# A spectral convolution block on one core: 1x1 chunks, taps, middle rows and column reads put at other places in the order

## What was changed

`A` chunks 4 and 5 move one column group later. The middle rows' even sums come after unit P1 of chunk 6, in place of P0 of chunk 7. Centre taps are written after chunks 1, 3, 5 and 7, in place of 2, 4, 6 and 7, and the taps of the lower row wait for the chunk below when they need it. Four taps run after column group 0; the taps left for the T1 stage are 4, all at its first group, where before they were 6 over three groups. `cols` is read ahead of the write of columns, and both first D4 stand ahead of the first E0.

```diff
--- before.py
+++ after.py
@@ -24,11 +24,12 @@
 CONV_ROWS = 16
 NCONV = S // CONV_ROWS
 CONV_OPS = len(TAPS) * 2
-CONV_EARLY = {("D2", 1): 4, ("D2", 2): 2, ("D2", 3): 3, ("D2", 4): 5, ("D2", 5): 2, ("D2", 6): 2, ("D2", 7): 2, ("A", 6): 5, ("A", 7): 3}
-CONV_PER_POST = [1, 2] + [1, 3] * 6 + [2, 1]
-ROW_TAPS = [3, 2, 1]
+CONV_EARLY = {("D2", 0): 4, ("D2", 1): 4, ("D2", 2): 2, ("D2", 3): 4, ("D2", 4): 2, ("D2", 5): 3, ("D2", 6): 2, ("D2", 7): 1, ("A", 6): 5, ("A", 7): 4}
+CONV_PER_POST = [1, 2] + [1, 3] * 6 + [1, 1]
+ROW_TAPS = 4
 LEAD_TAPS = {3: 3, 4: 3, 5: 3, 6: 3, 7: 3}
 MIDDLE = NCONV - 1
+LOWEST = sum(t // 3 < 2 for t in TAPS) * 2
 PSLOTS = 3
 NST = 4
 SLOT_FREE = ("G", "G2", "E0", "E1")
@@ -140,14 +141,14 @@
             order.append(("G2", 0))
         if g >= 1:
             order.append(("D3", g - 1))
-        if g in (0, 1, 2, 4):
-            reduce_next({0: 2, 1: 3, 2: 4, 4: 5}[g])
+        if g in (0, 1, 3, 5):
+            reduce_next({0: 2, 1: 3, 3: 4, 5: 5}[g])
         if g == 6:
             order.append(("W", 0))
     order += [("D2", 7), ("D3", 6), ("D3", 7)]
     reduce_next(6)
     reduce_next(7)
-    order += [("E0", 0), ("D4", 0), ("D4", 1), ("E1", 0), ("P0", 0), ("P1", 0)]
+    order += [("D4", 0), ("D4", 1), ("E0", 0), ("E1", 0), ("P0", 0), ("P1", 0)]
     for i in range(1, NG):
         order += [("E0", i), ("E1", i)]
         if i + 1 < NG:
@@ -451,13 +452,13 @@
                 next_x(3)
                 next_x(4)
                 for g in range(NG):
-                    if g >= 1:
-                        write_columns(g - 1, b, last)
                     if g + 2 < NG:
                         wait_filled(sp, ("D2", g), b, last)
                         read_tiles(cols, columns, g + 2, cols_full)
-                    if 1 <= g < 4:
-                        next_x(g + 4)
+                    if g >= 1:
+                        write_columns(g - 1, b, last)
+                    if g in (1, 2, 4):
+                        next_x({1: 5, 2: 6, 4: 7}[g])
                 write_columns(NG - 1, b, last)
                 wait_written(WR_PER, b)
                 read_tiles(back, spectra, 0, back_full)
@@ -887,9 +888,9 @@
                         if i + 1 < NCH:
                             split_high(i + 1, 1)
                         pad_chunk(i, k)
-                        if i in (2, 4, 6, 7):
+                        if i % 2 == 1:
                             wait_emptied(act, ("A", i), b)
-                            centre({2: 0, 4: 1, 6: 2, 7: 3}[i])
+                            centre(i // 2)
                     elif kind == "D2":
 
                         wait(u)
@@ -967,14 +968,14 @@
                 nc.vector.tensor_tensor(fxl[:, tiles, :], xs[:, k % 2, tiles, :], fxh[:, tiles, :].bitcast(F32),
                                         ALU.subtract).then_inc(x_low, 1)
 
-            def conv_step(n, base, centre_base, chunks=None):
+            def conv_step(n, base, centre_base, below):
+
 
                 j, tap, t = n // CONV_OPS, TAPS[n % CONV_OPS // CT], n % CT
                 if n % CONV_OPS == 0:
                     dve.wait_ge(centred, CT * (j + 1) + centre_base)
-                    if chunks is not None:
-                        c = min(2 * j + 2, NCH - 1)
-                        dve.wait_ge(emptied[c % PSLOTS], c // PSLOTS + 1)
+                if n % CONV_OPS == LOWEST and j < NCONV - 1:
+                    below(2 * j + 2)
                 if n >= CT:
                     dve.wait_ge(tapped, n - CT + 1 + base)
                 nc.vector.scalar_tensor_tensor(out=conv_out(t, j), in0=conv_view(t, j, tap),
@@ -1002,26 +1003,32 @@
                 for blk in range(CT):
                     even_sum(blk, b)
 
+            def below_lead(k):
+
+                dve.wait_ge(emptied[k % PSLOTS], k // PSLOTS + 1)
+
             lead = 0
             for k in range(NCH):
                 for half in range(2):
                     split_low(k, half, 2 * k + half + 1)
                 for _ in range(LEAD_TAPS.get(k, 0)):
-                    conv_step(lead, 0, 0, chunks=True)
+                    conv_step(lead, 0, 0, below_lead)
                     lead += 1
             for n in range(lead, CONV_OPS * MIDDLE):
-                conv_step(n, 0, 0, chunks=True)
+                conv_step(n, 0, 0, below_lead)
             middle_rows(0)
-            for n in range(CONV_OPS * MIDDLE, CONV_OPS * NCONV - sum(ROW_TAPS)):
-                conv_step(n, 0, 0, chunks=True)
+            for n in range(CONV_OPS * MIDDLE, CONV_OPS * NCONV - ROW_TAPS):
+                conv_step(n, 0, 0, below_lead)
 
             def batch(b, last):
                 wait = lambda u: wait_filled(dve, u, b, last)
                 count = [0]
-                row_tap = [CONV_OPS * NCONV - sum(ROW_TAPS)]
                 conv_base = CONV_OPS * NCONV * (b + 1)
                 centre_base = CT * NCONV * (b + 1)
                 early = [0]
+
+                def below(k):
+                    wait_emptied(dve, ("A", k), b)
 
                 def step(ins, name=None, wait_for=True):
 
@@ -1048,7 +1055,7 @@
 
                     if not last:
                         for _ in range(CONV_EARLY.get(u, 0)):
-                            conv_step(early[0], conv_base, centre_base)
+                            conv_step(early[0], conv_base, centre_base, below)
                             early[0] += 1
 
                 for u in (order_last if last else order):
@@ -1057,12 +1064,11 @@
                         continue
                     k = slot(u, last)
                     if kind == "T1":
+                        if i == 0:
+                            for n in range(CONV_OPS * NCONV - ROW_TAPS, CONV_OPS * NCONV):
+                                conv_step(n, CONV_OPS * NCONV * b, CT * NCONV * b, below)
                         if i in (1, 2):
                             even_low(i - 1)
-                        if i < len(ROW_TAPS):
-                            for _ in range(ROW_TAPS[i]):
-                                conv_step(row_tap[0], CONV_OPS * NCONV * b, CT * NCONV * b)
-                                row_tap[0] += 1
                         if i == 3:
                             dve.wait_ge(relu_done, NCONV * CT * (b + 1))
                             dve.wait_ge(wrapped, 2 * (b + 1))
@@ -1177,8 +1183,8 @@
                         if not last:
                             p = 2 * i + half
                             for n in range(conv_before(p), conv_before(p + 1)):
-                                conv_step(n, conv_base, centre_base)
-                            if p == 2 * NCH - 2:
+                                conv_step(n, conv_base, centre_base, below)
+                            if p == 2 * NCH - 3:
                                 middle_rows(b + 1)
                 assert count[0] == SMALL_PER, count
                 assert last or early[0] == sum(CONV_EARLY.values())
```

## The program it belongs to

```python
xr = jnp.einsum('bchw,oc->bohw', x, reduce_w) + reduce_b[:, None, None]
xr = lax.conv_general_dilated(xr, dw_w, (1, 1), 'SAME', feature_group_count=MID, ...)
xr = xr + dw_b[:, None, None]
xr = jax.nn.relu((xr - bn_mean[:, None, None]) * inv[:, None, None] + bn_beta[:, None, None])
fft_feat = jnp.fft.fft2(xr, norm='ortho')
qkv = fft_feat.reshape(Bsz, HEADS, MID // HEADS, HWn)
qn = qkv / jnp.maximum(nrm, NORM_EPS)
attn = jax.nn.softmax((jnp.einsum('bhcn,bhdn->bhcd', qn, qn) * temperature).real, axis=-1)
out = jnp.fft.ifft2(jnp.einsum('bhcd,bhdn->bhcn', attn, qkv.real), norm='ortho').real
gated = g[:, :, None, None] * xr      # g: two small layers on the mean of xr
fwm = jnp.fft.ifft2(fft_feat * jnp.fft.fft2(gated)).real
y = jnp.einsum('bchw,oc->bohw', jnp.concatenate([out, fwm], axis=1), post_w) + post_b[:, None, None] + x
```

## Where the time went without the edit

| what | value |
|---|---|
| median time | 3595.88 us |
| the profiled execution: its time / its span | 3597.24 us / 3595.4 us |
| TensorE matmul (PE) busy | 3174.6 us, 88% |
| VectorE (DVE) busy | 2722.2 us, 76% |
| ScalarE (ACT) busy | 2018.8 us, 56% |
| chain that ended last | DVE 45%, PE 38%, ACT 9%, issue 7%, DMA 1% |
| mean granted TensorE clock | 0.954 |

### Profiler output for the unedited kernel

One profiled execution on the slowest core, in us unless ns is written; L12 is line 12 of the kernel. 1 busy time (PEld: TensorE's weight loads), 2 busy tenths in 40 slices (PEclk: granted clock), 3 DMA queues, 4 the chain that ended last, 5 costly groups with the idle time before them and its releaser, 6 DMA issues.

```text
span 3595.4 us, 45734 instructions
## 1 busy us (share of the span) xinstructions
PE 3174.6 (88%) x17184; PEld 2326.8 (65%) x17184; DVE 2722.2 (76%) x3305; ACT 2018.8 (56%) x3251; POOL 450.1 (13%) x264
## 2 busy tenths in 40 slices
PE   5598998989989899898998989899898998989979
PEld 4357576675866658576575766758666585665738
DVE  6679686896868878687796868968688786877933
ACT  4554746556465564755647465564655647556452
POOL 0002020020201103011020200202012030110202
PEclk9799999999999999999999999999999999999989
DMA  4256565565655666566565655656556665565656
GB/s 142 84 179 217 182 199 176 180 206 191 208 185 190 185 208 194 187 198 193 173 222 188 196 179 182 205 183 212 175 185 191 207 199 182 190 190 193 198 171 199
DMA packets 539355, 676.38 MB, mean 188 GB/s; under 512 B 46944, under 2 KB 440320, under 8 KB 539136
## 3 DMA queue, kind: packets, MB, share of 16 engines
q1 hardware_dynamic: 539136, 673.46, 59.0%
HBM read 404.90 MB, written 268.44 MB: 187 GB/s over the span
## 4 chain that ended last, share of the span: by engine, by line
DVE 45%; PE 38%; ACT 9%; issue 7%; DMA 1%; SPq 0%; DVEq 0%; ACTq 0%
PE pslot L529 26%; DVE xr L980 25%; DVE xs L1172 7%; PE pslot L725 3%; DVE fxl L967 3%; PE pgram L692 2%; DVE Z L1105 2%; DVE fxl L1158 2%; DVE Z L1107 2%; PE pslot L610 1%; ACT fxh L748 1%; PE pslot L572 1%; ACT staged L859 1%; DVE el L1038 1%; PE pslot L592 1%
## 5 line engine op out<-in xcount | busy, mean ns | idle before, releaser
L980 DVE SCALAR_TENSOR_TENSOR xr<-padded,dw_sb,xr 128x1024 f32<-128x1024 f32 x1024 | 1433.5, 1450 | 1.5
L514 POOL TENSOR_TENSOR xs<-xs,turned 128x512 f32<-128x512 f32 (+1 forms) x256 | 448.8, 1756 | 3136.4 <-ACT turned L836 3115.1
L967 DVE TENSOR_TENSOR fxl<-xs,fxh 128x1024 fp32r<-128x1024 f32 x256 | 307.8, 1222 | 274.1 <-ACT fxh L748 273.9
L748 ACT ACTIVATE fxh<-xs 128x1024 fp32r<-128x1024 f32 x256 | 269.3, 1058 | 347.2 <-PE pslot L529 347.2
L835 ACT ACTIVATE turned<-pslot 128x504 f32<-128x504 f32 (+1 forms) x256 | 148.0, 578 | 543.6 <-PE pslot L529 543.6
L529 PE MATMUL pslot<-fxh,wrh 128*128 128x512 f32 x1024 | 418.2, 408 | 22.9 <-DVE fxl L967 22.8
L1172 DVE SCALAR_TENSOR_TENSOR xs<-pslot,po_b,xs 128x512 f32<-128x512 f32 x512 | 359.2, 742 | 104.2 <-PE pslot L529 104.2
L529 PE MATMUL pslot<-fxh,pwh 128*128 128x512 f32 x1024 | 415.3, 406 | 0.0
L529 PE MATMUL pslot<-fxl,pwh 128*128 128x512 f32 x1024 | 405.4, 396 | 0.0
L529 PE MATMUL pslot<-fxl,wrh 128*128 128x512 f32 x1024 | 405.3, 396 | 0.0
L529 PE MATMUL pslot<-fxh,wrl 128*128 128x512 f32 x1024 | 404.9, 395 | 0.0
(11 more groups left out here) (104 smaller groups left out, 5089.1 us busy)
## 6 DMA issues: line engine op xcount, KB each, us to landing
xs<-in_x SPq DMA_DIRECT2D x128, 1024.0 KB, 7.0
xs<-in_x SPq DMA_DIRECT2D x480, 256.0 KB, 4.0
out_y<-xs SPq DMA_DIRECT2D x480, 256.0 KB, 2.8
rows_to_columns<-staged SPq DMA_DIRECT2D x256, 256.0 KB, 3.7
cols<-rows_to_columns SPq DMA_DIRECT2D x128, 512.0 KB, 4.8
columns_to_rows<-staged SPq DMA_DIRECT2D x128, 512.0 KB, 3.3
pix<-columns_to_rows SPq DMA_DIRECT2D x128, 512.0 KB, 4.8
xs<-in_x SPq DMA_DIRECT2D x32, 192.0 KB, 4.8
```

What stands on the lines that cost most here:

```text
L514: nc.gpsimd.tensor_tensor(own, own, turned[:, half, :, 0:S * n], ALU.add).then_inc(even_in[half][i % 2], 1)
L748: nc.scalar.activation(fxh[:, tiles, :], xs[:, k % 2, tiles, :], ACT.Copy).then_inc(x_high, 1)
L967: nc.vector.tensor_tensor(fxl[:, tiles, :], xs[:, k % 2, tiles, :], fxh[:, tiles, :].bitcast(F32), ALU.subtract).then_inc(x_low, 1)
L980: nc.vector.scalar_tensor_tensor(out=conv_out(t, j), in0=conv_view(t, j, tap), scalar=dw_sb[:, t, tap:tap + 1], in1=conv_out(t, j), op0=AL ...
```

## Measured

Change in run time: +0.71%.

The kernel after takes 3621.84 us (median of 5 runs, 3612.92 to 3625.74), the kernel before 3595.2 us (5 runs, 3591.08 to 3596.28). The ratio is 1.0071, its 95% interval 1.0058 to 1.0084. The profiled execution has a span of 3616.7 us, and the mean granted TensorE clock fell from 0.954 to 0.948.

What follows compares the result with a forecast made beforehand. It took TensorE's waits for VectorE between images as the place to gain, with both engines nearly full in the column stage. TensorE's idle 21.8 us an image would fall by 8, over 15 turns 120 us: 3476 us, range 3440 to 3530.

Steps and rivals of the forecast that it cites:

- E0: A TensorE unit, first part of the last 1x1 convolution; D4 in front of it was to fill a 1.4 us gap.
- D4's order: At the start of the last 1x1 convolution: D4 in front fills a TensorE gap of 1.4 us; net nothing.
- the turn between two images: Where one image ends and the next begins: the last ReLU and the row transform behind it come 6.5 to 8 us sooner.
- the column stage: Stage of 51 us with VectorE busy 46.9 and TensorE 46.0: 0 to 2 us gained, with the earlier column reads.
- the ninth tap: Behind the last chunks: it takes as much as the 1.4 us TensorE gap that D4's order fills.
- the 1 us said to be given back: At the turn on VectorE: the middle rows' sums now hold up P0 of chunk 7, costing about 1 us.
- the prediction's 8.7 us: Work moved from ahead of the last tap: sums 2.6, three taps 3.7, two low parts about 2.4 us.
- a split held up by the centre taps: Column stage: centre taps precede group 0's squares on ScalarE by 2.2 us and delay a split by about 1 us.
- The way to slower that the prediction named: Column stage loses more than the turn gives back, some 2 us an image, giving 3626 us; slower 0.05.
- the load of the next image and ScalarE's evacuations: At the turn between images: these may keep 1 us of the gain; the load comes 3 us sooner.

Runs made afterwards that it cites:

- the kernel with the two separate waits: The changed kernel with only the changed order of the first two D4 undone: 3555.73 us, ratio 0.9898 to the kernel before.

## Afterwards

### Why the prediction was wrong

The prediction was 3476 us, 8 us an image less; measured were 3621.84 us, more than before. Three of its steps failed: D4's order, priced at nothing, cost the most; the turn between two images gave less than its sum; and the column stage lost where a small gain was forecast. The names used here are those of the units that each engine goes through in order: D4 transforms rows back, E0 and E1 are the first part of the last 1x1 convolution, one for each half of a chunk, P0 and P1 its second part, and W makes the attention's weights. A tap is one product of the 3x3 convolution on VectorE; low parts are the remainders of values that are split in two.

**The main cause is D4's order, which the prediction priced at nothing.** It said that D4 in front of E0 fills a gap of 1.4 us of TensorE, that the ninth tap takes as much, and that nothing remains. As a sum of waits that was nearly right: 2.51 us in two waits became 2.73 in one. What it left out is what TensorE's clock does behind them. In the kernel before, the granted clock was 1.00 behind two waits of 1.41 and 1.10 us with E0 and D4 between; after the change it falls during the single wait to its lower level (0.50, that is 1.2 of 2.4 GHz, from 1802.1 us until 1812), and E1, P0 and P1 of chunk 0 take 12.49 us where they took 8.44. The fall is in all 15 images of the changed kernel; in the kernel before the clock stayed at 1.00 there in 13 of 15. With only this order undone the changed kernel took 3555.7 us in place of 3621.8; with only this order put into the kernel before, it went from 3594.7 to 3616.0 us. The Trainium skill, "TensorE: Matmul & The Clock Gate", section "A second HAM failure mode: psum-queue depth-cycling", tells of a kernel in which short idles of TensorE between groups of matmuls that cycle through PSUM make its clock go up and down. By that section, the trace agrees: the wait ahead of E1 is one for a PSUM slot, that of the first D4, and the clock is 0.50 behind it.

Why one wait brings the clock down where two did not stays open. Its length alone does not tell: with D4's order alone the wait was only 1.5 us, TensorE idled less than before there, and the clock still fell below 0.8 in 12 of 15 images.

**The turn between two images was sized at 6.5 to 8 us an image and gave 5.4** (from E1 of chunk 0 to the last ReLU, 97.0 us before, 91.6 with D4's order undone). The mechanism was right: the last tap, the ReLU behind it and the row transform that waits for it come sooner, ScalarE keeps none of it, and TensorE's wait for the ReLU went from 5.7 us to 1.2. The term that was mis-sized is the 1 us said to be given back because the middle rows' sums hold up P0 of chunk 7; no row stood behind it. They hold it up by their full 2.7 us (they start at 1887.84, P0 starts at 1890.56), because VectorE had no slack there: in the kernel before, too, P0 followed three taps without a wait. With 2.7 us in place of 1, the prediction's 8.7 us come to 6.0, near the 5.4. The two parts that a run put into the kernel before alone, the sums moved and the low parts behind the taps, gave 2.2 us where the same reckoning gives 2.3. In the stretch with D4's order undone the mean clock is also higher than before (0.98 against 0.96); how much of the 5.4 us that gives is not shown. In the changed kernel 2 us of the 5.4 are lost again in the clock's fall (93.6 us).

**The column stage was to gain 0 to 2 us and lost 2.9 to 3.5** (from the gate's hidden layer to the low part of W 62.6 us before, 66.1 after, 65.5 with D4's order undone). The prediction took 2.5 us off because fewer taps remain behind column group 0, as four run in VectorE's idle time there, and gave back about 1 us for a split held up by the centre taps. The idle time was there. VectorE in the kernel before, with the only two waits for squares in this stage:

```profile
1710.61 0.69 DVE L1105 TENSOR_TENSOR Z<-half_sq 128x512 f32<-128x512 f32 x1 [0.84 <-ACT half_sq L900]
...
1721.08 0.69 DVE L1105 TENSOR_TENSOR Z<-half_sq 128x512 f32<-128x512 f32 x1 [3.06 <-ACT half_sq L900]
```

VectorE in the kernel after:

```profile
1724.30 0.69 DVE L1111 TENSOR_TENSOR Z<-half_sq 128x512 f32<-128x512 f32 x1 [3.07 <-ACT half_sq L901]
...
1726.11 4.85 DVE L981 SCALAR_TENSOR_TENSOR xr<-padded,dw_sb,xr 128x1024 f32<-128x1024 f32 x4
...
1743.56 0.69 DVE L1111 TENSOR_TENSOR Z<-half_sq 128x512 f32<-128x512 f32 x1 [1.67 <-ACT half_sq L901]
...
1774.94 0.69 DVE L1111 TENSOR_TENSOR Z<-half_sq 128x512 f32<-128x512 f32 x1 [1.54 <-ACT half_sq L901]
```

The four taps behind group 0 take 4.85 us, and up to the end of group 1 the stage is only 0.55 us longer for them (20.51 us where it was 19.96, means of 13 images). That step of the prediction was right. Behind that, up to the low part of W, there are 17 taps where there were 18, which is 1.2 us less work, and yet this part is 3.0 us longer. What the prediction left out are two waits. Each of the three waits in the rows after is for squares right behind a set of centre taps, which hold ScalarE for 2.2 us. The first wait was there before, one group later. The second and third, ahead of the squares of groups 2 and 6, had no counterpart: they take 1.7 and 2.8 us (means of 13 images; 1.7 and 2.1 with D4's order undone). Less the 1.2 us of the one tap they are 3.2, which accounts for the 3.0. With the set of centre taps ahead of group 6 put back behind chunk 6, on top of D4's order undone, the third wait fell from 2.1 to 0.9 us, the stage was 1.2 us shorter and the kernel 8 us faster. So the centre taps were just over half of that wait; 0.9 us remain without them. With the later 1x1 chunks put back instead, the stage was 1.0 us shorter and the kernel no faster. That the second wait comes from the centre taps ahead of it rests on the rows alone; no run moved them.

The way to slower that the prediction named, a column stage that loses more than the turn gives back, was right in its sign for that stage and wrong as the cause: with D4's order undone, the rest of the change leaves a gain of 39 us. That its 3626 us lie 4 us from the measured time is luck. Even those 3555.7 us are outside the predicted 3440 to 3530, by the turn and the column stage: 5.4 less 2.9 us an image, times 15, are 38 us and not 120.

What of the rest was right: the load of the next image and ScalarE's evacuations take nothing back (16.4 or 16.5 us from the last ReLU to the total of the sums in every kernel), and TensorE's wait for the column data (`cols`) went from 11.8 us in 14 waits to under 1 us.

### What to carry to other kernels

Merging two short waits of TensorE into one can cost more than their sum, when the clock falls with it: look at the granted clock of the stretch behind a wait, not at the waits alone. A reordering that is meant to fill a gap should be timed by itself; here one line hid a gain of 1% that the rest of the change had. Work put ahead of what another engine waits for is paid there: one set of centre taps, 2.2 us on ScalarE, cost VectorE 1.2 us of waiting. The price of an operation is to be taken from its own stage: the same tap took 1.2 us in one and 1.9 in another.

### What the runs showed of the hardware

With a single wait of about 1.5 us in this place the clock fell in most images but not in all: around E1 it was 0.57 in 9 images, 0.86 in 4 and 1.00 in 2 with one tap moved from behind the last chunk to behind column group 7, and that kernel's runs lay between 3568.92 and 3598.54 us, where the kernel with the two separate waits lay between 3553.84 and 3564.39. That the scatter comes from the clock fits these numbers and is not shown by itself.

A tap on VectorE takes 1.21 us in the column stage (four in 4.85 us) and 1.91 in the stage of the 1x1 convolution (three in 5.74), where GpSimd adds the turned half alongside (1.72 and 1.86 us beside the three taps at 1882 us). The Trainium skill, "SBUF — State Buffer", section "SBUF: two separate sides", has it that a VectorE operation with two SBUF inputs and a GpSimd operation that reads SBUF exclude each other for a whole instruction. By that, the trace agrees in kind: the three taps, which read two SBUF inputs, are 2.1 us longer while GpSimd works 3.6 us beside them.
